# Attention times context as three split products, with rows normalised first

## The edit

The softmax sums are inverted tile by tile, and ScalarE writes the normalised attention rows as a high part, VectorE the low part (`PH`). The context is split once for each batch (`PV`), with a column of ones, and `upd` becomes three products per tile, with the tile of context rows as the outer loop. The key product of batch 1 and the split of its context go to half-step 0, behind the scores; the split of batch 1's turned context goes behind the slots of batch 0; GpSimd's weight split goes ahead of its part of the slots. `combine2` moves from half-step 0 to 1. The load of `DB` goes ahead of the first group of routed rows. Result rows of batches 2 and 3 get places of their own, so that their loads no longer wait for combines; the context of those batches is loaded after all combines. Some constants move to memory that is reused later.

```diff
 ORDER_C = {
-    "pe": ("ctxT0 gt0 kk0 wih0 ctxT1 kk1",
+    "pe": ("ctxT0 gt0 kk0 wih0 ctxT1",
...
-           "12:final2 !6,7:ss -na 6,7:ss 8:lt0 9:lt1 !6,7:rsb !6,7:scores -za 6,7:rsb 6,7:scores -hb 6,7:-rb upd 0:slotT1 !6,7:-rb "
-           "12:xnT2 uT -nb 12:logits2 9:rank0 10:rank1 -zb 12:lt2 13:final3 13:rank2 13:xnT3 13:logits3 13:lt3 13:rank3"),
-    "act": ("ctxT0 gt0 whh0 kk0 wih0 ctxT1",
+           "12:final2 !6,7:ss -na 6,7:ss 8:lt0 9:lt1 !6,7:rsb !6,7:scores 0:kk1 -za 6,7:rsb 6,7:scores -hb 6,7:-rb upd 0:slotT1 !6,7:-rb "
+           "12:xnT2 6,7:-nb uT !6,7:-nb 12:logits2 9:rank0 10:rank1 -zb 12:lt2 13:final3 13:rank2 13:xnT3 13:logits3 13:lt3 13:rank3"),
+    "act": ("ctxT0 gt0 whh0 pv0 kk0 wih0 ctxT1",
...
-    "dve": ("ctxT0 gt0 kk0 combine0 slotsA0 slotsB0 wih0 ctxT1",
-            "=zb 0:slotT0 6:ctxT2 7:ctxT3 6:stats0 7:stats1 8:xnT0 9:xnT1 12:stats2 6:kk2 7:kk3 6:final0 7:final1 "
-            "6:slotT2 7:slotT3 lo ve 0:combine1 -ga 8:chooseA0 9:chooseA1 12:final2 maxA maxB vp 0:kk1 0:slotsA1 0:slotsB1 0:combine2 -za "
-            "1:combine3 2:ctx2 3:ctx3 4:slotsA2 4:slotsB2 5:slotsA3 5:slotsB3 8:chooseB0 9:chooseC0 9:chooseB1 10:placeB0 "
+    "dve": ("ctxT0 gt0 pv0 kk0 combine0 slotsA0 slotsB0 wih0",
+            "=zb 0:slotT0 0:ctxT1 6:ctxT2 7:ctxT3 6:stats0 7:stats1 8:xnT0 9:xnT1 12:stats2 6:kk2 7:kk3 6:final0 7:final1 "
+            "6:slotT2 7:slotT3 lo ve 0:combine1 -ga 6:pv2 7:pv3 8:chooseA0 9:chooseA1 12:final2 mulA minA mulB rcA minB plA rcB plB 0:kk1 0:pv1 0:slotsA1 0:slotsB1 -za "
+            "1:combine3 1:combine2 2:ctx2 3:ctx3 4:slotsA2 4:slotsB2 5:slotsA3 5:slotsB3 8:chooseB0 9:chooseC0 9:chooseB1 10:placeB0 "
...
-    "pool": ("slotsA0 weights0",
+    "pool": ("weights0 slotsA0",
...
             sp.wait_ge(sem("batch_c"), B)
             for e in range(2):
                 raw_in(sp, 1, e)
+            sp.dma_start(DB[:], down_b.rearrange("e d -> (e d)").partition_broadcast(P).rearrange("p (e d) -> p e d", d=D)).then_inc(sem("cw_raw"), 16)
             first_group_in(sp, 1)
-            sp.dma_start(DB[:], down_b.rearrange("e d -> (e d)").partition_broadcast(P).rearrange("p (e d) -> p e d", d=D)).then_inc(sem("cw_raw"), 16)
             moe_sp(sp, 1)
...
+                elif stage in ("phA", "phB"):
+                    for j in (0, 1) if stage == "phA" else (2, 3):
+                        act.wait_ge(sem("smax"), row_count(q, j) + 2)
+                        act.activation(PH[h][:, 0, j], scaled(h, j), ACT.Copy, scale=SM[h][:, 3, j:j + 1]).then_inc(sem("sexp"), 1)
+                elif stage == "pv":
+                    act.wait_ge(sem("pn"), n + 1)
+                    if n >= 2:
+                        act.wait_ge(sem("upd_ps"), 2 * ITERS - 1 + h)
+                    act.activation(PV[h][:, 0, :, 0:D], context_in(n, h)[1][:], ACT.Copy).then_inc(sem("kk_hi"), 1)
...
-                elif stage == "vp":
...
-                    step(dve.reciprocal(SM[h][:, 3], SM[h][:, 2]))
-                    chained()
-                    dve.tensor_copy(VP[h][:, :, D:D + 1], SM[h][:, 3].unsqueeze(2))
-                    for j in range(TT):
-                        ins = dve.tensor_scalar(VP[h][:, j, 0:D], values[:, j], SM[h][:, 3, j:j + 1], None, ALU.mult)
-                    ins.then_inc(sem("vp"), 1)
+                elif stage in ("rcA", "rcB"):
+
+                    for j in (0, 1) if stage == "rcA" else (2, 3):
+                        dve.wait_ge(sem("sexp"), row_count(q, j))
+                        dve.reciprocal(SM[h][:, 3, j:j + 1], SM[h][:, 2, j:j + 1]).then_inc(sem("smax"), 1)
+                elif stage in ("plA", "plB"):
+                    for j in (0, 1) if stage == "plA" else (2, 3):
+                        dve.wait_ge(sem("sexp"), row_count(q, j) + 2)
+                        dve.scalar_tensor_tensor(out=PH[h][:, 1, j], in0=scaled(h, j), scalar=SM[h][:, 3, j:j + 1], in1=PH[h][:, 0, j].bitcast(F32),
+                                                 op0=ALU.mult, op1=ALU.subtract).then_inc(sem("p_lo"), 1)
+                elif stage == "pv":
+                    dve.wait_ge(sem("kk_hi"), value_count(n))
+                    dve.tensor_tensor(PV[h][:, 1, :, 0:D], context_in(n, h)[1][:], PV[h][:, 0, :, 0:D].bitcast(F32), ALU.subtract).then_inc(sem("kk_lo"), 1)
...
-                    pe.wait_ge(sem("vp"), q + 1)
-                    for j in range(TT):
-                        for m in range(TT):
-                            ins = pe.matmul(bank(h, j)[:, 0:D + 1], HB[h][:, m, j * P:(j + 1) * P], VP[h][:, m, 0:D + 1], start=m == 0, stop=m == TT - 1)
+                        pe.wait_ge(sem("pool_c"), 21)
+                    if it == 0:
+                        pe.wait_ge(sem("kk_lo"), value_count(n))
+                    for m in range(TT):
+                        pe.wait_ge(sem("p_lo"), TT * q + m + 1)
+                        for j in range(TT):
+                            ins = product(pe, bank(h, j)[:, 0:D + 2], parts(PH[h], m, slice(j * P, (j + 1) * P)), parts(PV[h], m), m == 0, m == TT - 1)
```

More of the change, by code:

```diff
@@ L128, in build @@
         colv = sb("colv", [P, NCOLS])
-        rowv = sb("rowv", [P, NROWS])
         minus_half = sb("minus_half", [P, TT])
@@ L132, in build @@
         tanh_g = sb("tanh_g", [P, 4])
-        bb = sb("bb", [P, D])
-        g1 = sb("g1", [P, D])
-        be1 = sb("be1", [P, D])
         iota_e = sb("iota_e", [P, E])
@@ L154, in build @@
         S2 = [S2T[h][:, :, 0:D] for h in two]
+        with ExitStack() as shared:
+            PH = [sb(f"PH{h}", [P, 2, TT, T], F32R, shared) for h in two]
         with ExitStack() as shared:
@@ L222, in build @@
         NC = sb("NC", [P, TT, D], F32, part_a)
+        rowv = sb("rowv", [P, NROWS], F32, part_a)
+        bb, g1, be1 = [sb(name, [P, D], F32, part_a) for name in ("bb", "g1", "be1")]
         part_m = [ExitStack(), ExitStack()]
@@ L269, in build @@
         HTS = [sb(f"HTS{h}", [P, 2, C, T], F32R, part_c) for h in two]
-        VP = [sb(f"VP{h}", [P, TT, D + 4], F32, part_c) for h in two]
+        PV = [sb(f"PV{h}", [P, 2, TT, D + 2], F32R, part_c) for h in two]
         gbias = sb("gbias", [P, 3 * C], F32, part_c)
@@ L282, in build, with rows_in @@
                    for n in range(B)]
-        def rows_in(m, n):
-            return rows_of[n if m == 1 else n % 2]
+        def rows_in(m, n, kk):
+            if m == 0 and n >= 2:
+                return (SN, CN)[kk][n % 2][:]
+            return rows_of[n][:, kk]
         def logits_sb(h):
@@ L311, in root_rows, with scaled @@
         def root_rows(h):
-            return S0[h][:, 0]
+            return HB[h][:, HC - 1]
+        def scaled(h, j):
+            return S0[h][:, j - 2] if j >= 2 else S1[h][:, 2 * j:2 * j + 2].rearrange("p j d -> p (j d)")
         def squares(h):
@@ L367, in stages_c, with key_count, row_count, value_count @@
                         yield item.lstrip("-="), 2 * (q // (2 * ITERS)) + q % 2, q % 2, q // 2 % ITERS, q
+        def key_count(n):
+            return (2, 3, 5, 7)[n]
+        def row_count(q, j):
+            return 2 * TT * q + TT * (j // 2) + j % 2 + 1
+        def value_count(n):
+            return (1, 4, 6, 8)[n]
         def hidden_of(stage):
@@ L863, in results_in @@
                 for kk in range(2):
-                    sp.dma_start(rows_in(m, n)[:, kk], results[m][(kk * B + n) * T:(kk * B + n + 1) * T].rearrange("(j p) d -> p j d", p=P))\
-                      .then_inc(sem(f"rows{h}" if m == 0 or n < 2 else f"second_in{h}"), 16)
+                    sp.dma_start(rows_in(m, n, kk), results[m][(kk * B + n) * T:(kk * B + n + 1) * T].rearrange("(j p) d -> p j d", p=P))\
+                      .then_inc(sem(f"rows{h}" if n < 2 else f"second_in{h}"), 16)
             moe_sp(sp, 0)
@@ L871, in _ @@
                 sp.dma_start(residual(n, h)[:], x_base[0, n].rearrange("(j p) d -> p j d", p=P)).then_inc(sem(f"second_in{h}"), 16)
+                results_in(0, n, h)
+            sp.wait_ge(sem("combined"), B)
+            for n, h in of_pair[1]:
                 sp.dma_start(context_in(n, h)[0], ctx_in[n].rearrange("(j p) d -> p j d", p=P)).then_inc(sem(f"second_in{h}"), 16)
-            for n, h in of_pair[1]:
-                sp.wait_ge(sem("combined"), n - 1)
-                results_in(0, n, h)
             sp.wait_ge(sem("batch_c"), B)
@@ L992, in _ @@
                 elif stage == "weights":
+                    for v in two:
+                        pool.memset(PV[v][:, :, :, D:D + 2].bitcast(F32), 0.0).then_inc(sem("pool_c"), 1)
+                    pool.wait_ge(sem("pool_c"), 19)
+                    for v in two:
+                        pool.memset(PV[v][:, 0, :, D:D + 1].bitcast(F32), 1.0).then_inc(sem("pool_c"), 1)
                     pool.wait_ge(sem("cw_hi"), 1)
@@ L1119, in _ @@
                     for j in (0, 1) if stage == "expA" else (2, 3):
-                        act.wait_ge(sem("smax"), TT * q + j + 1)
```

(43 more changed lines are left out.)

## The program it belongs to

```python
Pn = rmsnorm(P, input_norm_w)                  # P: the context, 4 x 512 x 256
k_proj = Pn @ Wk.T
v_proj = Pn @ Wv.T
for _ in range(3):
    sn = rmsnorm(slots, slot_norm_w)           # 4 x 512 slots of 256
    scores = einsum('bkd,bmd->bkm', sn @ Wq.T, k_proj) * SCALE
    attn = softmax(scores, axis=-2)            # over the slots
    attn = attn / (sum(attn, axis=-1) + EPS)   # over the context rows
    updates = einsum('bkm,bmd->bkd', attn, v_proj)
    slots = gru_cell(updates, slots, ...)
```

## Where the time went without the edit

| | us |
|---|---|
| median of three runs | 1231.49 |
| profiled execution | 1232.07 |
| span of its profile | 1230.3 |
| TensorE matmul busy | 1072.2 (87%) |
| VectorE busy | 718.2 (58%) |
| ScalarE busy | 391.7 (32%) |
| GpSimd busy | 351.0 (29%) |

### Its profile

One profiled execution on the slowest core, in us unless ns is written; L12 is line 12 of the kernel. 1 busy time (PEld: TensorE's weight loads), 2 busy tenths in 40 slices (PEclk: granted clock), 3 DMA queues, 4 the chain that ended last, 5 costly groups with the idle time before them and its releaser, 6 DMA issues.

```text
span 1230.3 us, 17204 instructions
## 1 busy us (share of the span) xinstructions
PE 1072.2 (87%) x5754; PEld 868.3 (71%) x5754; DVE 718.2 (58%) x1793; ACT 391.7 (32%) x739; POOL 351.0 (29%) x289
## 2 busy tenths in 40 slices
PE   7899889999768885899999999999997369999990
PEld 5567667577557763688888877888884269998990
DVE  5566745766636654655555554545556446676664
ACT  2122132131226641333333332433322223333330
POOL 2414153050514431011111100111243715545610
PEclk8999999999879996999999999999998689999995
DMA  9001033000165562100000000000011565546316
GB/s 337 9 0 35 0 120 106 0 1 1 62 207 166 184 206 84 35 1 1 1 1 1 1 1 1 1 1 1 18 54 63 188 199 165 165 118 205 105 52 222
DMA packets 73264, 95.81 MB, mean 78 GB/s; under 512 B 6128, under 2 KB 59632, under 8 KB 73072
## 3 DMA queue, kind: packets, MB, share of 16 engines
q1 hardware_dynamic: 58576, 65.35, 16.8%
q0 software_dynamic: 14624, 29.64, 7.6%
HBM read 66.23 MB, written 28.74 MB: 77 GB/s over the span
## 4 chain that ended last, share of the span: by engine, by line
PE 51%; DVE 14%; another core or an unknown queue 12%; issue 8%; ACT 4%; DMA 4%; SPq 4%; POOL 2%; DVEq 0%; ACTq 0%; POOLq 0%
PE PS L207 12%; PE PS L209 11%; PE PS L208 11%; PE PS L1826 6%; PE PS L1711 2%; PE PS L1799 2%; PE PS L1596 2%; PE PS L1683 2%; POOL rstd L923 1%; ACT HB L1121 1%; DMA S<-routed 1%; DVE act L686 1%; DVE hs L665 1%; PE PS L1806 1%
## 5 line engine op out<-in xcount | busy, mean ns | idle before, releaser
L923 POOL TENSOR_TENSOR rstd<-ve,minus_half 128x4 f32<-128x4 f32 x40 | 45.3, 1132 | 354.1 <-DVE ve L1183 223.0
L562 POOL DMA_INDIRECT results<-S,place_of x80 | 77.6, 970 | 197.5 <-DVE S L710 113.1
L207 PE MATMUL PS<-xt,split 128*128 128x256 f32 x312 | 90.1, 289 | 10.3 <-issue 7.2
L1826 PE MATMUL PS<-VP,HB 128*128 128x257 f32 x384 | 86.4, 383 | 4.7 <-DVE VP L1522 4.7
L209 PE MATMUL PS<-xt,split 128*128 128x256 f32 x312 | 88.9, 285 | 0.0
L208 PE MATMUL PS<-xt,split 128*128 128x256 f32 x312 | 88.8, 285 | 0.0
L1826 PEld LDWEIGHTS PS<-VP,HB 128*128 128x128 f32 x384 | 72.0, 190 | 19.5 <-DVE VP L1522 9.9
L930 POOL DMA_INDIRECT routed<-S,dest x64 | 65.2, 1019 | 58.2 <-DVE dest L1286 40.9
L635 ACT ACTIVATE act<-PS,colv 128x256 f32<-128x256 f32 x84 | 39.8, 474 | 117.3 <-PE PS L209 90.2
L207 PE MATMUL PS<-split,hs 128*128 128x256 f32 x184 | 60.7, 330 | 14.0 <-DVE hs L665 12.2
L1602 PE MATMUL PS<-ones_bf 128*128 128x512 bf16 x200 | 56.8, 437 | 16.8 <-DMA routed<-S,dest 13.7
(11 more groups left out here) (338 smaller groups left out, 2890.0 us busy)
## 6 DMA issues: line engine op xcount, KB each, us to landing
S<-routed SPq DMA_DIRECT2D x44, 264.0 KB, 2.8
HB<-results SPq DMA_DIRECT2D x16, 512.0 KB, 6.5
routed<-blank SPq DMA_DIRECT2D x20, 264.0 KB, 4.6
raw<-gate_w SPq DMA_DIRECT2D x8, 512.0 KB
raw<-up_w SPq DMA_DIRECT2D x8, 512.0 KB
raw<-down_w SPq DMA_DIRECT2D x8, 512.0 KB
X<-x SPq DMA_DIRECT2D x4, 512.0 KB
raw<-m_w SPq DMA_DIRECT2D x8, 256.0 KB
```

Of the source, the lines that this page charges most:

```text
L207: pe.matmul(out_, a[1], b[0], start=first, stop=False)
L562: pool.indirect_dma_start(out=results[m], out_offset=bass.IndirectOffsetOnAxis(ap=place_of[:, i, a:a + 1], axis=0), in_=moe[m].y[:, i, a], ...
L923: pool.tensor_tensor(rstd[h][:], ve[h][:], minus_half[:], ALU.pow).then_inc(sem(name), 1)
L1826: ins = pe.matmul(bank(h, j)[:, 0:D + 1], HB[h][:, m, j * P:(j + 1) * P], VP[h][:, m, 0:D + 1], start=m == 0, stop=m == TT - 1)
```

## A guess before measuring

The prediction took TensorE to bound the recurrent stage, running almost without gaps. From 1231.5 us it took 6 (product), 12 (first steps) and 10 (bias load), giving 1203.5; it predicted 1203 us, between 1192 and 1217.

## Timing with the edit

The kernel now needs 2.8% less time.

The changed kernel takes 1197.01 us (median of four runs, 1195.24 to 1199.0) against 1231.62 us before (median of four): a ratio of 0.9719, with a 95% interval of 0.97 to 0.9739, or 34.6 us less. The profiled executions have spans of 1230.3 and 1194.6 us, 35.7 us apart.

| stretch | before, us | after, us | difference |
|---|---|---|---|
| start to the first product of attention and context | 502.97 | 494.45 | -8.5 |
| first to last (twelfth) such product | 396.45 | 382.03 | -14.4 |
| last product to the end of the gap before the second mixture of experts (split of its first rows) | 81.72 | 79.90 | -1.8 |
| that split to VectorE's first pass of the experts | 14.50 | 2.99 | -11.5 |
| from there to the end | 234.66 | 235.23 | +0.6 |

What follows compares the result with a forecast made beforehand.

Steps and rivals of the forecast that it cites:

- The bias load: Second mixture of experts: the 9.61 us load, issued last, ends the chain; issued before the waits for routing, hidden: 10 us.
- The first steps: Start of recurrent stage: batch 0's slots, written by 469.0 us, are turned only at 481.64; moving batch 1's keys saves 12 us.
- The product: Attention times context, each half-step: 7.20 us becomes 5.8 as 48 split products; 17 us over twelve, less 11, keeps 6.
- a stall near 2 us in four to six half-steps: Recurrent stage: VectorE's lateness of about 3.4 us less 1.53 us idle time leaves this stall; 11 us taken off.
- loses more: Half-step that holds two combines in a row: loses more than the stall near 2 us; no separate size given.
- The longer softmax, the strongest way to end slower: Exposed on TensorE every half-step: 4 us more than the product saves, 48 us against 22 gained, 1257 us; slower 0.04.

## Afterwards

### Why the direction was right, and two of the sizes were not

The kernel got 34.6 us faster, ratio 0.9719. No single part carries it: with all but the split product (and the new order of some loads) undone it kept 11.4 us, the earlier bias load is worth 10.5 us, making the key products of batch 1 later 9.0 us, and TensorE's order of two half-steps 2 to 4 us. The forecast was 28 us, 1203 us with a range of 1192 to 1217. That it came within 6 us is in part luck: the product was put 5 us too low, the first steps 3 us too high, and the order was not in the sum. (A half-step is one iteration of one batch, twelve in all, counted from 0; the turn of a tile is its transposition on TensorE.)

**The bias load** (10 us expected). Right. The load of 9 to 10 us ended the chain of waits before the second mixture of experts; issued before the routing it is hidden. VectorE's first pass stands 2.99 us behind the split of the first rows instead of 14.50, and with the load alone put back the kernel took 1208.66 us.

**The first steps** (12 us expected, from the time between writing and turning the slots of batch 0). The mechanism was right, the size a third too large. The turn does follow the writing at once, and comes 11.0 us earlier, but the first product of attention and context comes only 8.5 us earlier, and with the key products of batch 1 alone put back the kernel lost 9.0 us. Three things took the rest. The slots are written 1.6 us later than before (469.18 + 1.39 = 470.57 against 469.00): ahead of them stands the new split of the context on VectorE, which runs into GpSimd's weight split and lasts 3.95 us, while the same split later in the stage lasts 1.22; their own scaling, which ran beside that weight split before, got 3.0 us shorter. From the turn to the first scores 12.8 us pass instead of 11.2, at a granted clock of 0.50 instead of 0.70; the turn itself takes 1.98 us instead of 1.04. And from the first scores to the product 11.0 us pass instead of 10.1, with the key products now between them.

**The product** (17 us saved at 0.12 us a piece, 11 of them lost to VectorE, 6 left). It kept 11.4 us. The saving was near: 5.93 us against the estimate of 5.8, so 1.27 us in each half-step, 15 us together. The step that failed is the loss: "a stall near 2 us in four to six half-steps". The wait of TensorE measured at the turn of the update is 0.72 to 0.80 us in half-steps 2 to 7 and 0.65 in half-step 9, and there is none in 8, 10 and 11. The sum took every microsecond of VectorE's lateness as a stall of TensorE. VectorE is late by 1.4 us, where 1.9 was forecast, but TensorE has gate products of 2.8 us to do between the product and the turn, and VectorE needs only 2.1 us (636.79 to 638.86) for its reading: 0.7 us of lateness is free. When a part of VectorE's extra work was moved behind the reading in half-steps 4 and 5, the wait vanished there, and half-step 4 went from 32.9 to 31.8 us.

That the half-step with two combines in a row "loses more" came true: the wait in half-step 1 is 2.92 us, and it is gone in the kernel with all but the product undone, where one of the two combines stands in half-step 0 again. Half-steps 0 and 1 together are 2.2 us longer than before. The longer softmax, the strongest way to end slower, stayed hidden: TensorE starts on the first two tiles of attention rows while VectorE still writes the last two, so that even the wait of 0.27 us ahead of the product, which the kernel before had in eleven half-steps, is gone. So in half-steps 2 to 4 the product saves 1.27 + 0.27 us and gives back some 0.75, and they went from 33.6 to 32.8 us.

**The order in half-steps 6 and 7** had no term in the sum. There the other gate product stood ahead of the product, so nothing covered VectorE's reading and TensorE waited 2.2 us in each. With a gate product moved between, the waits are 0.8 us. With that order alone put back the waits returned to 2.2 us and half-steps 5 to 7 grew by 4.3 us, 2.8 of them the waits; the whole run showed 2.2 us, within the spread. Between the two kernels these three half-steps went from 125.2 to 115.0 us; with the order put back, alone or together with all but the product, they take 119.4. What part of that is clock stays open: over half-steps 6 and 7 the granted clock rose from 0.96 and 0.95 to 1.00, and with the order alone put back it fell to 0.92 in one of them.

### What to carry to other kernels

An engine that comes late costs its lateness less the work that the waiting engine still has in hand: read the time between the end of the one step and the start of the step that needs the result, not only whether an idle time has been used up. A load that a loop needs only at its entry is to be issued before the waits for data that come late anyway, and a first step that only the second of two streams needs belongs behind the first stream's start, into time that is otherwise spun away.

### What the runs showed of the hardware

A wait of TensorE could cost more than itself. In half-step 1 of the changed kernel a wait of 2.92 us stands at the turn; in the 10 us from 535 on the granted clock, third figure from the end, is 0.86 and 0.80:

```profile
527.40:535.00 7.60, 7.60 (x58) 7.26 (x57) 7.28 (x16) 1.97 (x4) 0.00 (x0) 1.00 0.01 2
535.00:540.00 5.00, 2.08 (x10) 1.55 (x9) 4.45 (x12) 0.69 (x1) 0.00 (x0) 0.86 0.33 98
540.00:545.00 5.00, 5.00 (x21) 4.21 (x20) 1.82 (x2) 1.75 (x2) 0.47 (x1) 0.80 0.32 112
545.00:550.00 5.00, 5.00 (x26) 4.12 (x24) 1.39 (x3) 3.42 (x5) 0.82 (x1) 1.00 0.00 0
```

5 x 0.14 + 5 x 0.20 = 1.7 us of clock are lost, of which some 0.2 lie within the wait (an estimate); the turn that follows takes 1.97 us, where it takes 1.09 after a wait of 0.80. It did not always come so. With the order of half-steps 6 and 7 put back, a wait of 2.16 us was followed by stretches at 0.92 and 0.74 in the one, and the other, with a wait of 2.16 us too, kept 1.00. Right behind waits of 0.7 to 0.8 us the clock stayed at 1.00. And it fell without such a wait: in half-step 5 of the changed kernel it was 0.67 from 692.3 to 697.3, and in the 20 us before TensorE had waited at most 0.4 us at a time; why, the traces do not show. Key products behind an idle time of 11.3 us, in the kernel before, ran 0.43 us apart at a granted clock of 0.50, the lower of the two levels, 1.2 GHz.

VectorE was slow beside GpSimd where the stage begins:

```profile
456.77 3.44 POOL L1018 TENSOR_TENSOR WHH<-HB,WHH 128x1536 fp32r<-128x1536 f32 x1
...
457.34 3.95 DVE L1551 TENSOR_TENSOR PV<-EMB,PV 128x1024 fp32r<-128x1024 f32 x1 [6.06 <-ACT PV L1143]
...
496.71 1.22 DVE L1551 TENSOR_TENSOR PV<-EMB,PV 128x1024 fp32r<-128x1024 f32 x1
```

VectorE's subtraction of 1024 columns lasts 3.95 us beside GpSimd's and 1.22 us elsewhere; before the change the scaling of the slots, 1.38 us elsewhere, took 4.42 beside the same weight split. The Trainium skill says on the page "GPSIMD Engine Reference" (Specifications) that GpSimd shares its SBUF interfaces with VectorE, and that VectorE's instructions contend there when they have two SBUF inputs or run in a two-port performance mode. The subtraction has two inputs, and the trace agrees: it ends 1.08 us behind GpSimd's (461.29 against 460.21). The slots' scaling reads one large tile and slowed as well; in which mode it ran no trace here shows.
